# Graph attention: queries and sums in one buffer, a ring of three gathered batches, three PSUM banks for the sums

### What does this kernel compute?

```python
q = (xn @ wq[l] + bq[l]).reshape(n, H, DH)          # n = 6250, H = 8, DH = 32; k and v alike
scores = jnp.einsum('ehd,ehd->eh', q[dst], k[src]) * scale
m = jax.ops.segment_max(scores, dst, num_segments=n)
ex = jnp.exp(scores - m[dst])
z = jax.ops.segment_sum(ex, dst, num_segments=n)
agg = jax.ops.segment_sum((ex / z[dst])[:, :, None] * v[src], dst, num_segments=n)
```

### What was edited?

`queries` goes away as a buffer: the query tile `t` now lies in the slot `t + 1` of `sums`, and an add no longer relies on cleared sums, since it multiplies the old content by a flag `keep` that is 0 at the first pair of a node tile and 1 after it. `kv` becomes a ring of three batches. The messages of all four quarters of period `n` are those of batch `n - 2`, and the stage has one more period. `sum_p` has three banks instead of two; `small` moves into the bank `turned`. `messages` stands ahead of `products` within a quarter, `rescale` at quarter 0 instead of 2, and the weights' transposes and the copy to `W` at quarter 2 instead of 1.

```diff
-DVE_AT = 6
+DVE_AT = 2
+RING = 3
...
-        sums = sb(ctx, "sums", [P, NT * XW])
+        sums = sb(ctx, "sums", [P, (NT + 1) * XW])
+        keep = sb(ctx, "keep", [P, NBA * GB])
...
+                @block.tensor
+                def _(pe):
+                    pe.wait_ge(keep_s, 3)
+                    pe.matmul(keep_p[:, 0:NBA * GB], ones[0:1, :], keep_row[0:1, :], start=True, stop=True).then_inc(keep_bc, 1)
+
...
+                    v.tensor_copy(tile_f[:, :], nt_pe[0:1, PE_AT:PE_AT + NBA * GB]).then_inc(keep_s, 1)
+                    v.memset(keep_row[0:1, 0:1], 0.0).then_inc(keep_s, 1)
+                    v.wait_ge(keep_s, 1)
+                    v.tensor_tensor(out=keep_row[0:1, 1:NBA * GB], in0=tile_f[0:1, 1:NBA * GB], in1=tile_f[0:1, 0:NBA * GB - 1],
+                                    op=ALU.is_equal).then_inc(keep_s, 1)
+                    v.wait_ge(keep_bc, 1)
+                    v.tensor_copy(keep[:, :], keep_p[:, 0:NBA * GB])
...
-        def project(l, queries=None, own_t=None):
+        def project(l, own_t=None):
...
+                            v.wait_ge(zero_s, 1)
...
-                            at = (t * 2 + k) * D
+                            at = (t * 2 + k) * XW + XW
...
-                            v.tensor_copy(queries[:, bass.ds(at, D)], res[:, k, 0:D])
+                            v.tensor_copy(sums[:, bass.ds(at, D)], res[:, k, 0:D])
...
-        def attend(l, queries, own_t):
+        def attend(l, own_t):
...
-            LAST_N = NBA + 1
+            LAST_N = NBA + 2
+            TURN = 2 * RING
...
-                kv = sb(ph, "kv", [P, 2 * UB, 2 * D])
+                kv = sb(ph, "kv", [P, RING * UB, 2 * D])
...
-                sum_p = [pb(ph, f"sum_p{j}") for j in range(2)]
+                sum_p = [pb(ph, f"sum_p{j}") for j in range(RING)]
...
-                small = pb(ph, "small")
+                small = turned[:, 2 * P:2 * P + H]
...
-                    for n in range(first, 2):
-                        period(n, n % 2, n // 2)
-                    with eng.Fori(1, (NBA - 1) // 2) as t:
-                        for b in range(2):
-                            period(t * 2 + b, b, t)
-                    for n in range((NBA - 1) // 2 * 2, last + 1):
-                        period(n, n % 2, n // 2)
-
-                def message(n, q):
-
-                    back, j = (2, q + 2) if q < 2 else (1, q - 2)
-                    if isinstance(n, int) and not 0 <= n - back < NBA:
-                        return None
-                    return back, j
+                    for n in range(first, TURN):
+                        period(n, n % 2, n // 2, n % RING)
+                    with eng.Fori(1, NBA // TURN) as t:
+                        for b in range(TURN):
+                            period(t * TURN + b, b % 2, t * RING + b // 2, b % RING)
+                    for n in range(NBA // TURN * TURN, last + 1):
+                        period(n, n % 2, n // 2, n % RING)
+
+                def has_message(n):
+                    return not isinstance(n, int) or 0 <= n - 2 < NBA
...
-                        def period(n, par, t):
+                        def period(n, par, t, ring):
...
-                            a = ndrel_d[:, bass.ds(n * UB, UB)]
-                            wait(sp, far_s_s, n * GQ - GQ)
-                            sp.dma_start(ndrel_u[:, par, :], a).then_inc(ndrel_in[par], 16)
+                            if not isinstance(n, int) or n > 0:
+                                a = ndrel_d[:, bass.ds(n * UB - UB, UB)]
+                                wait(sp, far_s_s, n * GQ - 2 * GQ)
+                                sp.dma_start(ndrel_u[:, 1 - par, :], a).then_inc(ndrel_in[1 - par], 16)
+                            if isinstance(n, int) and n == NBA:
+                                return
...
-                        periods(sp, period, 0, NBA - 1)
+                        periods(sp, period, 0, NBA)
...
-                        def period(n, par, t):
+                        def period(n, par, t, ring):
...
-                                    wait(g, msg_s, n * GQ - 2 * GQ + j // 2 + 1)
+                                    wait(g, msg_s, n * GQ - RING * GQ + j // 2 + 1)
...
-                                    slot = par * UB + u
+                                    slot = ring * UB + u
...
-                        def period(n, par, t):
+                        def period(n, par, t, ring):
...
-                                mj = message(n, q)
-                                if mj:
-                                    back, j = mj
-                                    c = n * GQ - back * GQ + j
-                                    a.wait_ge(w_s, n - back + 1)
+                                if has_message(n):
+                                    c = n * GQ - 2 * GQ + q
+                                    a.wait_ge(w_s, n - 1)
...
-                                                 W[:, (par + back) % 2, :, 4 * j:4 * j + 4].rearrange("p r u -> p u r"),
+                                                 W[:, par, :, 4 * q:4 * q + 4].rearrange("p r u -> p u r"),
...
+                                    a.wait_ge(delta_s, n)
...
+                                    wait(a, rescaled, n * 2 - 2)
+                                    a.activation(scale[:, :], small, ACT.Exp).then_inc(scale_s, 1)
...
-                                if q == 1 and has_chain(n):
-                                    a.wait_ge(delta_s, n)
-                                    wait(a, rescaled, n * 2 - 2)
-                                    a.activation(scale[:, :], small[:, 0:H], ACT.Exp).then_inc(scale_s, 1)
+                                if q == 2 and has_chain(n):
...
-                                if message(n, 1 if q == 0 else 2):
-                                    if q == 0:
-                                        hot_for_sums(n - 2, par, t, 3)
-                                    else:
-                                        hot_for_sums(n - 1, 1 - par, t + par, q - 1)
+                                if q < 3 and has_message(n):
+                                    hot_for_sums(n - 2, par, t, q + 1)
+                                if q == 3 and has_message(n + 1):
+                                    hot_for_sums(n - 1, 1 - par, t + par, 0)
...
-                        def products(n, par, t, q):
+                        def products(n, par, t, ring, q):
...
-                                            in1=kv[:, par * UB + 4 * q:par * UB + 4 * q + 4, 0:D],
+                                            in1=kv[:, ring * UB + 4 * q:ring * UB + 4 * q + 4, 0:D],
...
-                        def messages(n, par, q, back, j):
-                            c = n * GQ - back * GQ + j
-                            m_par = (par + back) % 2
-                            v.wait_ge(w_s, n - back + 1)
+                        def messages(n, par, ring, q):
+                            c = n * GQ - 2 * GQ + q
+                            slot = (ring + 1) % RING * UB + 4 * q
+                            v.wait_ge(w_s, n - 1)
...
-                            v.tensor_tensor(out=heads(msg[:, q % 2, :, 0:D]),
-                                            in0=heads(kv[:, m_par * UB + 4 * j:m_par * UB + 4 * j + 4, D:2 * D]),
-                                            in1=W[:, m_par, 0:H, 4 * j:4 * j + 4].rearrange("p r u -> p u r")
+                            v.tensor_tensor(out=heads(msg[:, q % 2, :, 0:D]), in0=heads(kv[:, slot:slot + 4, D:2 * D]),
+                                            in1=W[:, par, 0:H, 4 * q:4 * q + 4].rearrange("p r u -> p u r")
...
-                        def add(c, i, tile):
+                        def add(c, bank, tile):
...
-                            v.tensor_tensor(out=at, in0=at, in1=sum_p[i][:, 0:XW], op=ALU.add).then_inc(add_s, 1)
+                            v.scalar_tensor_tensor(out=at, in0=at, scalar=keep[:, bass.ds(c, 1)], in1=sum_p[bank][:, 0:XW],
+                                                   op0=ALU.mult, op1=ALU.add).then_inc(add_s, 1)
...
-                        def period(n, par, t):
-                            lo = n * GB - GB - DVE_AT
+                        def period(n, par, t, ring):
+                            lo = n * GB - 2 * GB - DVE_AT
+                            bank = (ring + 1) * GB - DVE_AT
...
-                            b_par = 1 - par
-                            if not (isinstance(n, int) and n == 0):
-                                tiles = registers(DVE_E, nt_dve[0:1, bass.ds(n * GB - GB, GB)])
+                            if has_message(n) or has_message(n - 1):
+                                tiles = registers(DVE_E, nt_dve[0:1, bass.ds(n * GB - 2 * GB, GB)])
...
-                                mj = message(n, q)
-                                adds = message(n, q - 1) if q else message(n - 1, GQ - 1)
+                                adds = has_message(n) if q else has_message(n - 1)
```

(56 more changed lines are left out.)

### What did one profiled run look like?

One profiled execution on the slowest core, in us unless ns is written; L12 is line 12 of the kernel. 1 busy time (PEld: TensorE's weight loads), 2 busy tenths in 40 slices (PEclk: granted clock), 3 DMA queues, 4 the chain that ended last, 5 costly groups with the idle time before them and its releaser, 6 DMA issues. The chain is left out here.

```text
span 5421.4 us, 84036 instructions
## 1 busy us (share of the span) xinstructions
PE 3907.1 (72%) x17588; PEld 3053.2 (56%) x17589; DVE 3578.0 (66%) x9836; ACT 2224.0 (41%) x5509; POOL 3331.6 (61%) x3005
## 2 busy tenths in 40 slices
PE   2696777677777687777676777777777767777759
PEld 1344555555555476766544555555555556767746
DVE  3695777778777754444376777777777854444448
ACT  0114555555555423333202555555555523333312
POOL 1215666556666368888823566665566638888867
PEclk9897888988889878888888989889888878888879
DMA  4366666666666457666534666666666646666658
GB/s 120 122 203 181 188 191 196 186 186 194 190 195 191 146 114 137 122 126 133 101 104 152 190 188 193 193 190 191 183 190 197 191 104 127 122 132 127 122 143 238
DMA packets 664059, 880.71 MB, mean 162 GB/s; under 512 B 126257, under 2 KB 492269, under 8 KB 664013
## 3 DMA queue, kind: packets, MB, share of 16 engines
q0 software_dynamic: 261248, 529.64, 40.5%
q1 hardware_dynamic: 369907, 322.55, 19.5%
q10 hardware_dynamic: 32860, 28.05, 1.8%
HBM read 749.33 MB, written 130.59 MB: 162 GB/s over the span
## 5 line engine op out<-in xcount | busy, mean ns | idle before, releaser
L774 POOL DMA_INDIRECT kv<-kv_scratch,src_u x1760 | 1749.7, 994 | 1118.6 <-issue 576.0
L1049 PE MATMUL sum_p<-msg,hot_s 128*128 128x273 f32 x3520 | 1129.5, 472 | 581.5 <-DVE msg L903 424.4
L1232 POOL DMA_INDIRECT sum_scratch<-ysum,dest x800 | 1258.3, 1573 | 244.5 <-issue 195.4
L1049 PEld LDWEIGHTS sum_p<-msg,hot_s 128*128 128x128 f32 x3520 | 752.5, 223 | 876.1 <-issue 704.3
L888 DVE TENSOR_TENSOR prod<-qe,kv 128x1024 f32<-128x1024 f32 x440 | 539.0, 1225 | 631.6 <-DMA kv<-kv_scratch,src_u 449.5
L1037 PE MATMUL qe<-queries,hot_q 128*128 x3520 | 914.1, 407 | 50.5 <-ACT hot_q L796 39.0
L1037 PEld LDWEIGHTS qe<-queries,hot_q 128*128 128x128 f32 x3520 | 728.8, 211 | 197.4 <-issue 69.0
L805 ACT ACTIVATE hot_s<-iota_f,ndrel_u 128x128 f32<-128x128 f32 x1760 | 558.5, 388 | 459.7 <-PE sum_p L1049 206.2
L903 DVE TENSOR_TENSOR msg<-kv,W 128x1024 f32<-128x1024 f32 x440 | 536.7, 1220 | 0.0
L895 DVE TENSOR_REDUCE S<-prod 128x32 f32<-128x1024 f32 x440 | 534.7, 1215 | 0.4
L1471 PE MATMUL w_p<-xT,w_s 128*128 128x128 f32 x3200 | 475.8, 319 | 0.0
(11 more groups left out here) (227 smaller groups left out, 5105.5 us busy)
## 6 DMA issues: line engine op xcount, KB each, us to landing
drow<-drel_scratch SPq DMA_DIRECT2D x220, 256.0 KB
ea<-in_edge_attr SPq DMA_DIRECT2D x100, 512.0 KB
srow<-in_src_rows SPq DMA_DIRECT2D x100, 512.0 KB
kv<-kv_scratch,src_u POOLq DMA_INDIRECT x1760
kv_scratch<-res SPq DMA_DIRECT2D x100, 256.0 KB, 2.0
hin<-h_scratch SPq DMA_DIRECT2D x154, 128.0 KB
h_scratch<-res SPq DMA_DIRECT2D x150, 128.0 KB, 1.7
masks<-mask_scratch SPq DMA_DIRECT2D x110, 128.2 KB
```

Source lines behind the costliest of these rows:

```text
L774: g.indirect_dma_start(out=kv[:, slot, :], out_offset=None, in_=KVd, in_offset=bass.IndirectOffsetOnAxis(ap=src_u[:, par, u:u + 1], axis=0 ...
L1049: ins = pe.matmul(sum_p[i][:, 0:XW], hot_s[:, q % 2, 2 * i + u, :], msg[:, q % 2, 2 * i + u, :], start=(u == 0), stop=(u == 1))
L1232: g.indirect_dma_start(out=sum_d[r], out_offset=bass.IndirectOffsetOnAxis(ap=dest[:, k, j:j + 1], axis=0), in_=ysum[:, k, j, :], in_offset ...
```

### How fast was the old version?

| | before |
|---|---|
| median of 3 runs | 5409.42 us (5408.68 to 5429.54) |
| the profiled execution: its time, its span | 5423.1 us, 5421.4 us |
| busy over the span: PE, DVE, ACT, POOL | 3907.1, 3578.0, 2224.0, 3331.6 us |
| stretch 1000 to 1300 us (inside `attend` of layer 0): PE, DVE, ACT, POOL busy | 222.98, 232.03, 165.33, 179.71 us |
| the same stretch: mean granted clock, DMA share, rate | 0.88, 0.64, 190 GB/s |
| gathers (L774) in the same stretch | 182, median 946 ns |

### Faster or slower?

The kernel now needs 2.2% more time.

The changed kernel takes 5531.66 us (median of 9 runs, 5518.17 to 5562.09) against 5412.88 us before (10 runs): ratio 1.0225, interval 1.0204 to 1.0245. It is slower, where about 5000 us was forecast.

The account below looks back on a forecast made before the run. The prediction took a loop of buffers, not an engine, to bound the attention stages' 26.1 us batch. From 5409 us it took 430 for shorter batches and added 20 for tail and projections: about 5000 us, from 4900 to 5150.

Parts of the forecast that it names:

- The loop of buffers bounds the batch: Attention stages: no engine fills the 26.1 us batch; GpSimd waits 5.5 us for messages, VectorE 4.0 us for gathered rows.
- More lead for the gathers should remove both waits: Third ring slot: about a batch of lead instead of half removes GpSimd's 5.5 us and VectorE's 4.0 us a batch.
- part of VectorE's waits for sums and spread queries should go too: Attention batches: part of VectorE's other 2 us of waits should go, so 22.2 us a batch was taken.
- A batch of 22.2 us, 430 us less: Attention stages: each of 110 batches falls from 26.1 us by 3.9 us, 430 us in all.
- 20.6 us had been forecast for it: GpSimd's time for a batch: 26.1 us less the 5.5 us wait for messages.
- The add 0.06 us dearer, 55 us in all: VectorE's eight adds a batch take three operands: 0.06 us dearer each, 0.5 us a batch.
- Some 20 us for the longer tail and the projections: One more period of messages in each stage and a projection waiting for cleared sums: together some 20 us added.
- The transfer engines' share rises to about 0.75: Transfer engines in the attention stages: their share was to rise from 0.64 to about 0.75.
- The strongest way to the other side: slow transfers, 5480 us: Gathers: slow transfers make rows late, batch stays 26.1 us, about 5480 us; chance of slower by over 0.5%: 0.04.

### Why was the prediction wrong?

**The main cause of the outcome.** The third slot lets GpSimd issue gathers for long stretches without a stop (93 of over 12 us in the two attention stages, where there had been 4), and in these TensorE's finished sums and spread queries reach VectorE and ScalarE late, the first sum of a batch by a median of 12.0 us in 24 of the 55 batches of layer 0. VectorE's idle time ahead of the adds rose from 58.6 to 592.6 us, as much as its wait ahead of the products, mostly for gathered rows, had fallen (631.6 to 101.1 us). With a pause of GpSimd of about 1 us twice in a batch, and nothing else changed, the wait ahead of the adds was 51.4 us and the kernel took 5288.87 us instead of 5531.66 us. That is faster than the kernel before by 2.6% (ratio 0.9737, 0.972 to 0.9753).

- *The loop of buffers bounds the batch, VectorE waiting for rows and GpSimd for messages.* Right for VectorE's part: its wait for rows went as forecast. GpSimd's wait for messages didn't go. It was 62.9 us from 1000 to 1300 us before and 68.2 us after, since the messages are held up with everything on VectorE.
- *More lead for the gathers should remove both waits, and part of VectorE's waits for sums and spread queries should go too*: this is the step that failed. It took GpSimd's pauses for idle time only. With fewer pauses (53 waits for messages instead of 101 from 500 to 1800 us) GpSimd issued for longer without a stop, and the waits for sums grew by as much as the waits for rows fell. In a stall VectorE forms no messages, so GpSimd in the end runs out of slots and stops. 14 of the 24 late first sums of layer 0 arrived within 2.6 us after the last gather before a stop and 4 just after the next had begun, but 6 arrived in the middle of its issuing.
- *A batch of 22.2 us, 430 us less.* Measured 27.1 and 26.6 us in the two layers. With the pauses a batch is 24.7 us. From 500 to 1800 us, 51.5 batches, the fills and the waits for them take 99.0 + 42.1 us, 2.7 us a batch. Without them it would be an estimated 22.0 us, if the sums were still on time; GpSimd sets this figure, since it waits for almost nothing else there, and 20.6 us had been forecast for it. So the batch of 22.2 us was about the right size for a case that no run reached.
- *The add 0.06 us dearer, 55 us in all.* Right: 496 against 432 ns, 436.5 - 379.9 = 56.6 us. It is at most half of the 119 us that the kernel lost. Of the rest, VectorE's idle time in the two stages grew by 52.9 us in the profiled executions, 41.8 us of it ahead of the messages, where it had not waited before.
- *Some 20 us for the longer tail and the projections.* Too much: the projections took 5.0 us more, and from the last product to the end of a stage it is 37.1 and 36.8 us instead of 34.4 and 33.8 us.
- *The transfer engines' share rises to about 0.75.* It stayed at 0.63, as the batch got no shorter.
- *The strongest way to the other side: slow transfers, 5480 us.* The time is near by luck, the mechanism is not. With rows of an eighth of the width the transfer engines' share fell to 0.22, the changed kernel took 5528.0 us (some 36 us of it a fill that was added), and the wait ahead of the adds was 597.1 us. The Trainium skill, "SBUF — State Buffer", section "SBUF: two separate sides", says that transfers and compute engines do not slow each other in SBUF. As far as the amount of data goes, this run agrees: a product of VectorE took 1221 ns with full rows and 1218 ns with narrow ones. The same section says that TensorE never waits on another engine there. These runs show TensorE's results late while GpSimd issues, but not that a port of SBUF is what holds them, so they neither bear that sentence out nor go against it.

The gather's lead was not the cause by itself. With three slots and the lead cut back to half a batch the kernel took 5479.87 us, and the wait ahead of the adds was still 425.7 us: GpSimd waited for messages no more often (42 times from 500 to 1800 us), and 87 of its stretches without a stop were still over 12 us long. Nor was it the new order of the work. The kernel before, with rows of an eighth of the width, stopped as seldom (106 such stretches) and got its results as late: ScalarE's wait ahead of the step that needs the spread queries rose from 198.3 to 608.5 us, and it took 5531.5 us (one run). Nor is a smaller number of pairs in flight a gain of its own: the kernel before with two pairs took 5450.89 us (ratio 1.004, 1.0027 to 1.0052), the changed kernel with two pairs 5350.95 us (ratio 0.9849, 0.9818 to 0.988). There GpSimd's waits for landings made 142 pauses from 500 to 1800 us, and the wait ahead of the adds was 17.3 us.

Three things stay open. By which way GpSimd's issuing holds TensorE's results back wasn't found. The rows don't tell whether the matmuls themselves or only their signals are late, since the ends of matmuls are modelled. And it is not shown how a pause works. The stretches stayed under 12 us in every kernel whose results came on time, but in three stalls a stop of 1.4 to 1.5 us did not end them, so where a pause falls may count as much as that there is one. No run moved the pauses to other places.

### What carries over to other kernels?

Before a buffer is added to take a wait away, ask what the waiting engine stops doing while it waits: here GpSimd stopped issuing, and once it no longer did, TensorE's results came late. Where gathers are issued by GpSimd all the time, set the recorded ends of matmuls against the starts of what waits for them, and try a short pause of GpSimd or fewer gathers in flight; it costs a few lines. A wait whose releaser the profile doesn't name has to be read from the program.

### What did the runs show of the hardware that was not expected?

- TensorE's results came late with GpSimd issuing indirect gathers back to back (0.95 us each, 0.30 us between them): the first sum of a batch a median of 12.0 us after the recorded end of its matmuls in 24 of the 55 batches of layer 0, at most 15.4 us. With two pairs in flight, or with the pauses, no first sum of a batch was late in either layer.
- It didn't depend on the amount of data in the changed kernel: 185 GB/s and 49 GB/s gave 592.6 and 597.1 us of waiting ahead of the adds.
- A gather of 128 rows cost GpSimd the same at 256 bytes a row as at 2048: 1032 against 1036 ns in the changed kernel.
- The kernel before had the effect too, small: 58.6 us ahead of its adds. With narrow rows it waited for messages 50 times instead of 101 from 500 to 1800 us and took 5531.5 us in its one run, longer than with full rows (5430.4 us) although its gathers moved an eighth of the data (some 21 us are a fill that was added).
- TensorE's granted clock fell in a stall, from 1.00 to 0.50 (the lower of its levels, 1.2 GHz) between 1126 and 1132 us, after the end of its last matmul at 1124.4 us; the first spread after it took 3.52 us instead of 1.89 us.
